# A rebuilt front, and the first 25 gate rows transposed by VectorE by way of DRAM, in a megakernel of attention and experts

## The chip, the cores and the metric

The kernel runs on one core of a Trainium2 chip. The metric is the device time of one execution in microseconds, the median over runs. The text uses the profile's short names: PE is TensorE, DVE is VectorE, ACT is ScalarE, POOL is GpSimd, SP is SyncE, whose queue issues most DMAs.

## What is computed

The reference, cut to what matters (x is 4 x 1024 x 512, all float32):

```python
# layer 0: attention with a conditioning row X1 per batch
Q2 = X2 @ Wq2 + bq2; K2 = X2 @ Wk2 + bk2; V = concat(X1e, X2) @ Wv + bv
A = softmax(Q2 @ K2.T * s) - alpha * softmax(Q1 @ K1.T * s)   # X1e is one row repeated: the second is uniform
x = x + A @ V
# layer 1: a channel mix with 16 experts chosen by a hash of the token
xprev = concat(shift_state, x[:, :-1]); dx = xprev - x
xk = x + dx * time_maa_k;  xr = x + dx * time_maa_r
e_idx = token_ids * 5099 % 16          # each expert takes at most 256 tokens, in order
h = square(relu(expert_in @ w_key));  y = h @ w_value      # per expert, rows of xk
x = x + sigmoid(xr @ w_recept.T) * y
```

## The kernel before

The kernel is written engine by engine, with semaphores placed by hand; each engine runs its instructions in the order in which they are written. Every float32 operand of a product is split into a rounded part (hi, by ACT) and its rest (lo, by DVE), and each product is three matmuls (`mm3`, L1159 to L1161).

**Front.** SP loads Wq2 and Wk2 in two halves of columns each (L349), then half of x of batch 0, the token ids, six small tensors that share the semaphore `ld_small` (L360; three of them are rows of 512 floats spread over 128 partitions), and the upper half of Wv. PE transposes the 32 blocks of both weights (L1169), then the first half of x (L1183), then makes M = Wq2 Wk2^T, one tile of 128 rows after the other, each over four chunks of the shared dimension. Beside it go the transposes of the conditioning rows (`cond4`, L1201, behind `ld_small`), their product with Wv (L1209, the row of cond), and the counts of tokens per expert (L1214 to L1217). DVE works out the tokens' slots: part beside the tiles of v (`slots_beside_value`), the rest in one piece (`token_slots`) in the second score tile.

**Batches.** For each of four batches PE transposes x in two halves (`transpose_x`), makes z = x M (`z_tiles`, four tiles per half of the queries), v (`v_tiles`, in the first score tile), and then works through eight score tiles of 128 queries. A tile s is: scores, the maximum (DVE, L826), the exponential (ACT, L534), a block transpose of the probabilities (DVE, L831), 16 small moves into PSUM (ACT and DVE), hi and lo, and the product with v one tile later (`values`). PE goes on to the next tile meanwhile.

**Gate rows.** There are 32 gate rows n of 128 tokens, LAG = 7 tiles behind the scores. DVE makes xr = x + (x_prev - x) mr in three steps (`shifted_rows`, L800, L802, L804; three late rows are POOL's). In tile n + 7 PE transposes the row in four 128x128 blocks (`transpose_xr`, L1291), ACT and DVE split it (`gate_split`), PE multiplies by w_recept^T (`gate_product`), ACT takes it out of PSUM and POOL scatters it to DRAM by slot. L = 25 is the first of the seven rows that fall after the last score tile.

**Experts.** 16 experts with loads, splits and two products each, in loops; the change does not touch them.

Lines that order the tile on DVE:

```python
if i and s + 2 >= LAG and s < NT - 2:
    shifted_rows(s + 2 - LAG)
if i:
    pv_evacuate(b, i - 1)
for g in range(2):
    p_lo_part(b, i, g)
```

Of the kernel before, what the change touches and what calls it, by code (L numbers as in the profile page):

```python
# [13 lines left out]
P = 128  # L14
# [4 lines left out]
def build(nc, A):  # L19
# [16 lines left out]
    LAG = 7  # L36
    ACT_MOVES = 12
# [8 lines left out]
    shift_dram = nc.dram_tensor("shifted", (B, P + 1, D), F32, kind="Internal").ap()  # L46
    crow_dram = nc.dram_tensor("cond_rows", (B, D), F32, kind="Internal").ap()
# [6 lines left out]
    with ExitStack() as ctx:  # L54
# [119 lines left out]

        ps = ctx.enter_context(nc.psum_tensor("ps", [P, 8, 512], F32))
        score_ps = ps[:, 0:2, :].rearrange("p a n -> p (a n)")
        row_ps = ps[:, 4, :]
        misc_ps = ps[:, 2, :]
        counts_ps = ps[:, 3, 0:B * E]
        total_ps = ps[:, 3, B * E:B * E + E]  # L180

        def tr_bank(n):
            return ps[:, n if n < TR0 else (0, 1, 4, 5)[(n - TR0) % 4], :]
# [17 lines left out]
        ld_wqk = [sem(f"ld_wqk{i}") for i in range(4)]  # L201
# [26 lines left out]
        g_stored = [sem(f"g_stored{i}") for i in range(5)]  # L228
        xr_pool, xr_pool_step, part_step = sem("xr_pool"), sem("xr_pool_step"), sem("part_step")
# [52 lines left out]

        def xr_row(n):
            return x_in[:, (2, 3, 0)[n - L], :] if n in POOL_GATES else xr[:, n % 2, :]
# [60 lines left out]
        def _(sp):  # L345
            x_in_flat = x_in[:].rearrange("p j d -> p (j d)")
            for i, sem_half in enumerate(ld_wqk):
                raw, name, h = (wq_raw, wk_raw)[i // 2], ("Wq2", "Wk2")[i // 2], i % 2 * (D // 2)
                sp.dma_start(raw[:, :, h:h + D // 2], A[name][:, h:h + D // 2].rearrange("(c p) e -> p c e", p=P)  # L349
                             ).then_inc(sem_half, 16)  # L350
# [25 lines left out]

            load_half(0, 1, TR(0, 3))
# [12 lines left out]

            for b in range(1, B):
                load_half(b, 1, TR(b, 3))
                if b < B - 1:
                    load_half(b + 1, 0, TR(b, 7))
                wait_x1(sp, b - 1, LATE - 1)
                wait_x1(sp, b - 1, J - 1)
                store_base(b - 1)
                load_row(b)
                if b < B - 1:

                    sp.wait_ge(xr_ok, J * b)
                    sp.wait_ge(xk_step, 3 * J * b)
                    sp.wait_ge(based, 16 * b)
                    load_residual(b + 1)
# [21 lines left out]

            sp.wait_ge(out_done, OUT(B - 1, 18) + 1)
            for u in range(UNITS):
                load_unit(0, u)
# [33 lines left out]
        def _(act):  # L463
# [10 lines left out]
            for k in range(2 * DC):  # L474
                tr_split(k, (wqT_hi, wkT_hi)[k // DC][:, k % DC, :])
# [8 lines left out]
            for k in range(DC):  # L484
                act.wait_ge(out_done, k + 1)
                hi(m_hi[:, k, :], out_bank(k), out_hi, scale=SCALE)

            def z_split(b, k0):
                for c in range(DC):
                    act.wait_ge(out_done, OUT(b, k0 + c) + 1)  # L490
# [27 lines left out]
            def batch(b):  # L518
                if b:
                    x_split(b, 0)  # L520
                x_split(b, 1)
# [116 lines left out]
        def _(dve):  # L638
# [12 lines left out]
            for k in range(2 * DC):  # L651
                dve.wait_ge(tr_hi, k + 1)
                lo((wqT_lo, wkT_lo)[k // DC][:, k % DC, :], tr_bank(k), (wqT_hi, wkT_hi)[k // DC][:, k % DC, :], tr_lo)
# [8 lines left out]
            x_split(0, 0)  # L662

            def m_split(k):
                dve.wait_ge(out_hi, k + 1)
                stt(m_lo[:, k, :], out_bank(k), SCALE, m_hi[:, k, :].bitcast(F32), ALU.mult, ALU.subtract
                    ).then_inc(out_free, 1)

            m_split(0)
# [5 lines left out]
            op.then_inc(u_ok, 1)  # L675
            dve.wait_ge(consts_ok, 1)
            link(ts(rest[:], alpha[:], -1.0, 1.0, ALU.mult, ALU.add))
            ts(mean_w[:], mean_w[:], alpha[:], None, ALU.mult).then_inc(mean_ok, 1)
            m_split(1)
# [6 lines left out]
            m_split(2)  # L686
# [4 lines left out]
            dve.wait_ge(misc_done, 1)  # L691
            nc.vector.tensor_copy(condT[:].rearrange("p c b -> p (c b)"), misc_ps[:, 0:DC * B]).then_inc(misc_ok, 1)
            m_split(3)
# [6 lines left out]

            dve.wait_ge(out_done, OUT0)
# [723 lines left out]
```

## Time and profile before

| | us |
|---|---|
| median of 3 runs | 1055.37 (1054.38 to 1055.66) |
| the profiled execution, its own time | 1053.85 |
| its span in the profile | 1052.1 |
| PE busy | 1030.3 |
| DVE busy | 705.7 |
| ACT busy | 549.1 |
| POOL busy | 519.0 |

The mean granted clock of PE is 0.999 of full speed. The profile is of one execution. Its page has busy times, 40 equal slices of the span, the DMA queues, the chain of work that ended last and the costliest groups. Views of the trace can be asked beside it: who waited for whom (a releaser is inferred from semaphores), groups by line, timelines of an engine, and DMA traffic in a window. Matmuls are pipelined: one reads longer than the step from one start to the next. Attention ends near 660 us, and the experts take the rest.

### The profile page before, as it was taken

The numbers are of one execution on the slowest core, as the hardware profiler recorded it, in microseconds if no ns is written. First come the engines' busy times: TensorE is split into PE (matmuls) and PEld (weight loads), VectorE is DVE, ScalarE is ACT, GpSimd is POOL, SyncE is SP. The second block draws the span as 40 slices with busy tenths as digits, with TensorE's granted clock in tenths as the row PEclk, the third lists the DMA queues.
The fourth block names the chain that finished last, engine by engine and source line by source line (L and its number), as shares of the span: only waits on it lengthen the run. The fifth ranks groups of instructions, "written<-read, shape, count | busy, mean of one in ns | idle before, by whom it ended". The sixth has DMA issues, their size and how long they took to land.

```text
span 1052.1 us, 15552 instructions
## 1 busy us (share of the span) xinstructions
PE 1030.3 (98%) x5370; PEld 876.9 (83%) x5370; DVE 705.7 (67%) x908; ACT 549.1 (52%) x964; POOL 519.0 (49%) x422
## 2 busy tenths in 40 slices
PE   7999999999999999999999999999999999999997
PEld 6777788888887888888888888789999999999996
DVE  5596476367466367566357476887888877888874
ACT  3335465345455235456335466466666656666553
POOL 0072456365355283454382657744445544455544
PEclk9999999999999999999999999999999999999999
DMA  8400013200132400132300331599999999999983
GB/s 311 179 32 1 21 41 116 115 1 21 39 132 82 149 11 11 41 121 81 129 12 11 107 134 41 190 254 259 270 238 251 278 243 270 263 245 256 262 226 40
DMA packets 140264, 144.15 MB, mean 137 GB/s; under 512 B 71720, under 2 KB 106536, under 8 KB 138168
## 3 DMA queue, kind: packets, MB, share of 16 engines
q1 hardware_dynamic: 129816, 116.22, 36.9%
q0 software_dynamic: 10400, 27.31, 10.5%
q8 instruction: 28, 0.46, 0.2%
q14 instruction: 20, 0.16, 0.1%
HBM read 108.86 MB, written 34.65 MB: 136 GB/s over the span
## 4 chain that ended last, share of the span: by engine, by line
PE 84%; DVE 2%; DMA 1%; issue 1%; POOL 0%; ACT 0%; SPq 0%; POOLq 0%; DVEq 0%; ACTq 0%
PE ps L1159 27%; PE ps L1161 27%; PE ps L1160 27%; PE ps L1291 1%; PE ps L1183 1%; DMA x_in<-in_x 1%; DMA xrow<-xk_slots 0%; DMA xk_slots<-xk,row_idx 0%; PE ps L1271 0%; DVE x_before L910 0%; POOL h_lo L1120 0%; SPq L420 0%; DVE pT_lo L649 0%; POOLq L54 0%; DVE xr L802 0%
## 5 line engine op out<-in xcount | busy, mean ns | idle before, releaser
L649 DVE TENSOR_TENSOR wu_lo<-w_raw,wu_hi 128x1024 fp32r<-128x1024 f32 x128 | 187.7, 1494 | 27.1 <-ACT wu_hi L465 26.3
L1120 POOL TENSOR_TENSOR h_lo<-hsq,h_hi 128x512 fp32r<-128x512 f32 x64 | 99.3, 1553 | 171.3 <-DVE hsq L937 171.3
L499 ACT ACTIVATE ps<-prob_t 32x256 f32<-32x256 f32 x368 | 139.3, 379 | 25.9 <-DVE prob_t L831 21.6
L1159 PE MATMUL ps<-xe_hi,wu_hi 128*128 128x256 f32 x512 | 144.9, 283 | 2.3 <-DVE xe_lo L885 2.3
L1161 PE MATMUL ps<-xe_hi,wu_lo 128*128 128x256 f32 x512 | 144.9, 283 | 0.0
L1160 PE MATMUL ps<-xe_lo,wu_hi 128*128 128x256 f32 x512 | 144.9, 283 | 0.0
L465 ACT ACTIVATE wu_hi<-w_raw 128x1024 fp32r<-128x1024 f32 x128 | 129.8, 1048 | 0.0
L534 ACT ACTIVATE prob<-ps,neg_max 128x1024 f32<-128x1024 f32 x32 | 35.7, 1117 | 158.7 <-DVE neg_max L826 158.7
L1159 PE MATMUL ps<-v_hi,pT_hi 128*128 128x512 f32 x256 | 101.9, 398 | 2.2 <-DVE pT_lo L649 2.0
L1159 PE MATMUL ps<-xT_hi,z_hi 128*128 128x512 f32 x256 | 102.2, 399 | 0.2 <-ACT prob L534 0.2
L604 ACT ACTIVATE relu<-ps 128x512 f32<-128x512 f32 x64 | 38.3, 599 | 122.5 <-PE ps L1161 122.5
L1159 PEld LDWEIGHTS ps<-xe_hi,wu_hi 128*128 128x128 f32 x512 | 98.2, 192 | 3.3 <-issue 2.7
L1159 PE MATMUL ps<-wu_hi,h_hi 128*128 128x512 f32 x256 | 99.9, 390 | 0.6 <-POOL h_lo L1120 0.6
L1161 PE MATMUL ps<-xT_hi,z_lo 128*128 128x512 f32 x256 | 99.9, 390 | 0.0
L1160 PE MATMUL ps<-wu_lo,h_hi 128*128 128x512 f32 x256 | 99.8, 390 | 0.0
L1161 PE MATMUL ps<-v_hi,pT_lo 128*128 128x512 f32 x256 | 99.8, 390 | 0.0
L1160 PE MATMUL ps<-v_lo,pT_hi 128*128 128x512 f32 x256 | 99.6, 389 | 0.0
L1161 PE MATMUL ps<-wu_hi,h_lo 128*128 128x512 f32 x256 | 99.6, 389 | 0.0
L1160 PE MATMUL ps<-xT_lo,z_hi 128*128 128x512 f32 x256 | 99.6, 389 | 0.0
L1160 PEld LDWEIGHTS ps<-xe_lo,wu_hi 128*128 128x128 f32 x512 | 98.2, 192 | 0.6
L1161 PEld LDWEIGHTS ps<-xe_hi,wu_lo 128*128 128x128 f32 x512 | 98.2, 192 | 0.0
L826 DVE TENSOR_REDUCE neg_max<-ps 128x1 f32<-128x1024 f32 x32 | 39.1, 1223 | 63.9 <-PE ps L1161 63.8
(184 smaller groups left out, 2371.5 us busy)
## 6 DMA issues: line engine op xcount, KB each, us to landing
w_raw<-in_L_cond_w_key SPq DMA_DIRECT2D x64, 512.0 KB, 7.5
w_raw<-in_L_cond_w_value SPq DMA_DIRECT2D x64, 512.0 KB, 5.5
g_row<-gate_slots SPq DMA_DIRECT2D x16, 514.0 KB, 5.7
x_in<-in_x SPq DMA_DIRECT2D x8, 1024.0 KB, 6.3
x<-in_x SPq DMA_DIRECT2D x4, 2048.0 KB, 8.4
out<-x SPq DMA_DIRECT2D x4, 2048.0 KB, 9.7
xrow<-xk_slots SPq DMA_DIRECT2D x64, 128.0 KB, 6.0
wv_raw<-in_L_cond_Wv SPq DMA_DIRECT2D x2, 1024.0 KB, 11.0
```

The source lines that it names most:

```text
L465: nc.scalar.activation(out, in_, func, bias=bias, scale=scale).then_inc(done, 1)
L499: op = nc.scalar.activation(out, in_, ACT.Copy)
L534: nc.scalar.activation(prob[:], score_ps, ACT.Exp, bias=neg_max[:, i:i + 1], accum_out=row_sum[:, i:i + 1]).then_inc(exp_done, 1)
L604: nc.scalar.activation(relu[:, g % 2, :], ps[:, 2 + g, :], ACT.Relu).then_inc(relu_ok, 1)
L649: tt(out, in_, hi_part.bitcast(F32), ALU.subtract).then_inc(done, 1)
L826: nc.vector.tensor_reduce(neg_max[:, i:i + 1], score_ps, AX.X, ALU.max, negate=True).then_inc(max_done, 1)
L1120: tt(h_lo[:, 2 * g:2 * g + 2, :].rearrange("p f n -> p (f n)"), hsq[:, g % 2, :], h_hi[:, 2 * g:2 * g + 2, :].rearrange("p f n -> p (f n)" ...
L1159: nc.tensor.matmul(out, l_hi, r_hi, start=start, stop=False)
L1160: nc.tensor.matmul(out, l_hi, r_lo, start=False, stop=False)
L1161: return nc.tensor.matmul(out, l_lo, r_hi, start=False, stop=stop)
L1183: op = nc.tensor.transpose(tr_bank(TR0 + DC * p + c)[:, t * P:(t + 1) * P], x_in[:, t, c * P:(c + 1) * P], ident[:])
L1291: op = nc.tensor.transpose(gate_t_bank(n)[:, c * P:(c + 1) * P], xr_row(n)[:, c * P:(c + 1) * P], ident[:])
```

## The change

It does five things.

1. The weights come in eight quarters, Wq2 and Wk2 in turn, each with its own semaphore. PE runs six transposes of the identity first (WARM), and builds M by chunk of the shared dimension (`m_part`), between the transposes of the quarters; the four tiles of M have a PSUM bank each. The transposes of cond stand ahead of the third part, the first half of x ahead of the fourth.
2. The second half of x of each batch is transposed after the first of the four z tiles (`z_tiles`), not ahead of them; in batch 0 the counts move behind z.
3. The slots are worked out in other pieces: spread over value tiles 1 to 7, a piece `spare_slots` in the second score tile, and the rest beside z of the second half (`slots_beside_z`).
4. Rows 0 to 24: DVE writes the row by chunk of every fourth column (`by_chunk`), SP stores it to DRAM (`gate_rows`) and loads it back in four loads so that each 32x32 block lies in its place, and one DVE block transpose into PSUM (`gate_transpose`) takes the place of PE's four transposes. The row is still made in tile n + 5, and is transposed in tile n + 6.
5. So that the products match, w_recept and rows 25 to 31 are transposed by PE from every fourth column (`gate_chunk`). The loads of units 1 to 7 of expert 0 stand behind row 24 on SP.

```diff
@@ sync
-                raw, name, h = (wq_raw, wk_raw)[i // 2], ("Wq2", "Wk2")[i // 2], i % 2 * (D // 2)
-                sp.dma_start(raw[:, :, h:h + D // 2], A[name][:, h:h + D // 2].rearrange("(c p) e -> p c e", p=P)
+                raw, name, h = (wq_raw, wk_raw)[i % 2], ("Wq2", "Wk2")[i % 2], i // 2 * P
+                sp.dma_start(raw[:, :, h:h + P], A[name][:, h:h + P].rearrange("(c p) e -> p c e", p=P)
...
+            def store_gate_row(n):
+                sp.wait_ge(xr_ok, n + 1)
+                sp.dma_start(xr_dram[n % 2], xr_row(n)).then_inc(xr_out, 16)
+
+            def load_gate_row(n):
+                sp.wait_ge(xr_out, 16 * (n + 1))
+                if n:
+                    sp.wait_ge(g_t_done, n)
+                rows = xr_dram[n % 2].rearrange("(s k) (a m) -> a k s m", k=32, a=4)
+                for a in range(4):
+                    sp.dma_start(xr_blocks[32 * a:32 * a + 32, :].rearrange("k (s m) -> k s m", m=P), rows[a]
+                                 ).then_inc(xr_in, 16)
...
+            for n in range(J - ROW_AHEAD - 1):
+                gate_row(n)
+            for b in range(1, B):
+                made = J * b - ROW_AHEAD
+                store_gate_row(made - 1)
+                load_half(b, 1, TR(b, 3))
+                load_gate_row(made - 1)
...
             sp.wait_ge(out_done, OUT(B - 1, 18) + 1)
-            for u in range(UNITS):
+            load_unit(0, 0)
+            gate_row(L - 1)
+
+            for u in range(1, UNITS):
                 load_unit(0, u)
@@ vector
+                part = xr_part[:]
...
-                tt(row, row, tile(b, j), ALU.add).then_inc(xr_ok, 1)
+                if n < L:
+                    tt(by_chunk(xr_row(n)), in_order(part), in_order(tile(b, j)), ALU.add).then_inc(xr_ok, 1)
+                else:
+                    tt(xr_row(n), part, tile(b, j), ALU.add).then_inc(xr_ok, 1)
+
+            def gate_transpose(n):
+                dve.wait_ge(xr_in, 64 * (n + 1))
+                nc.vector.transpose(gate_t_bank(n).rearrange("p (c s k) -> p s c k", c=DC, k=32),
+                                    xr_blocks.rearrange("p (s c i) -> p s c i", c=DC, i=32)).then_inc(g_t_done, 1)
...
+                    if s + 1 >= LAG and i < J - 1:
+                        gate_transpose(s + 1 - LAG)
                     if i:
                         pv_evacuate(b, i - 1)
...
                     if b == 0 and i == 1:
-                        token_slots()
+                        spare_slots()
@@ tensor
+            for k in range(WARM):
+                nc.tensor.transpose(m_bank(3)[:, 0:P], ident[:], ident[:])
...
+            def m_part(c):
+                pe.wait_ge(tr_lo, 2 * c + 2)
+                for t in range(DC):
+                    op = mm3(m_bank(t), wqT_hi[:, c, t * P:(t + 1) * P], wqT_lo[:, c, t * P:(t + 1) * P],
+                             wkT_hi[:, c, :], wkT_lo[:, c, :], c == 0, c == DC - 1)
...
                 for t in range(DC):
+                    if p == 0 and t == 1:
+                        transpose_x(b, 1, False)
...
-                    op = nc.tensor.transpose(wr_bank(g)[:, c * P:(c + 1) * P], wr_raw[:, c, g * P:(g + 1) * P],
-                                             ident[:])
+                    op = nc.tensor.transpose(wr_bank(g)[:, c * P:(c + 1) * P], gate_chunk(wr_raw[:, c, :], g), ident[:])
...
                 for i in range(J):
                     n = J * b + i - LAG
-                    if n >= 0:
-                        if i == 3:
-                            pe.wait_ge(row_ok, b + 1)
-                        transpose_xr(n)
                     scores(b, i)
```

How the instructions stand now is shown at three places. The line numbers of the changed kernel are its own.

The first is the start of PE's program. Before, all of both weights and half of x are transposed ahead of the product:

```order
L1169 MATMUL ps<-ident,wq_raw 128x128 x16
L1169 MATMUL ps<-ident,wk_raw 128x128 x16
L1183 MATMUL ps<-ident,x_in 128x128 x16
L1159 MATMUL ps<-wkT_hi,wqT_hi 128x512
L1160 MATMUL ps<-wkT_lo,wqT_hi 128x512
L1161 MATMUL ps<-wkT_hi,wqT_lo 128x512
```

And in the changed kernel:

```order
L1245 MATMUL ps<-ident 128x128 x6
L1254 MATMUL ps<-ident,wq_raw 128x128 x4
L1254 MATMUL ps<-ident,wk_raw 128x128 x4
L1254 MATMUL ps<-ident,wq_raw 128x128 x4
L1254 MATMUL ps<-ident,wk_raw 128x128 x4
L1238 MATMUL ps<-wkT_hi,wqT_hi 128x512
L1239 MATMUL ps<-wkT_lo,wqT_hi 128x512
L1240 MATMUL ps<-wkT_hi,wqT_lo 128x512
```

The product starts behind half of the weights; the other quarters follow between its parts.

The second is PE between the second and the third part of the product in the changed kernel, with the semaphores that each row waits for (`ld_small` is that of the six small loads):

```order
L1254 MATMUL ps<-ident,wq_raw 128x128 [waits tr_lo,ld_wqk6]
L1254 MATMUL ps<-ident,wq_raw 128x128 x3
L1254 MATMUL ps<-ident,wk_raw 128x128 [waits tr_lo,ld_wqk7]
L1254 MATMUL ps<-ident,wk_raw 128x128 x3
L1294 MATMUL ps<-ident,cond 128x4 [waits ld_small,tr_lo]
L1294 MATMUL ps<-ident,cond 128x4 x3
L1238 MATMUL ps<-wkT_hi,wqT_hi 128x512 [waits tr_lo]
```

The wait for the small loads now stands in the middle of the product; before, it stood after three quarters of it.

The third is DVE in a steady tile, the second of batch 1. Before:

```order
L826 TENSOR_REDUCE neg_max<-ps 128x1
L831 STREAM_TRANSPOSE prob_t<-prob 128x1024
L832 RECIPROCAL row_inv<-row_sum 128x1
L780 COPY ps<-prob_t 32x8x32 x4
L800 TENSOR_TENSOR xr<-x 128x512
L802 TENSOR_TENSOR xr<-xr,mr_row 128x512
L804 TENSOR_TENSOR xr<-xr,x 128x512
L766 SCALAR_TENSOR_TENSOR x<-ps,row_inv,x 128x512
L649 TENSOR_TENSOR pT_lo<-ps,pT_hi 128x512 x2
L649 TENSOR_TENSOR xrT_lo<-ps,xrT_hi 128x512
```

And in the changed kernel:

```order
L903 TENSOR_REDUCE neg_max<-ps 128x1
L908 STREAM_TRANSPOSE prob_t<-prob 128x1024
L909 RECIPROCAL row_inv<-row_sum 128x1
L843 COPY ps<-prob_t 32x8x32 x4
L863 TENSOR_TENSOR xr_part<-x 128x512
L865 TENSOR_TENSOR xr_part<-xr_part,mr_row 128x512
L874 TENSOR_TENSOR xr<-xr_part,x 128x4x32x4
L880 STREAM_TRANSPOSE ps<-xr 128x4x4x32
L825 SCALAR_TENSOR_TENSOR x<-ps,row_inv,x 128x512
L706 TENSOR_TENSOR pT_lo<-ps,pT_hi 128x512 x2
L706 TENSOR_TENSOR xrT_lo<-ps,xrT_hi 128x512
```

The block transpose of the row before (L880) is new; it waits for that row's four loads, with the evacuation and the pT_lo behind it.

## Rows read from the trace of the kernel before

**Rows 1.** The page: busy time, share of the span and instructions by engine.

```profile
PE 1030.3 (98%) x5370; PEld 876.9 (83%) x5370; DVE 705.7 (67%) x908; ACT 549.1 (52%) x964; POOL 519.0 (49%) x422
```

**Rows 2.** Waits of PE: who for whom, us in total, times, longest.

```profile
PE ps L1169 <- DMA wq_raw<-in_L_cond_Wq: 4.8, 1, 4.8
PE ps L1183 <- DMA x_in<-in_x: 2.4, 2, 1.5
...
PE ps L1159 <- DVE pT_lo L649: 2.0, 2, 1.8
PE ps L1159 <- DVE v_lo L649: 1.1, 1, 1.1
PE ps L1159 <- DVE z_lo L772: 0.7, 1, 0.7
```

**Rows 3.** The chain that ended last, batch 1: start us, us, what.

```profile
273.86 0.44 PE ps L1291 x4
...
288.01 0.44 PE ps L1291 x4
```

**Rows 4.** Timeline of DVE, tiles 8 and 9: start, us, instruction, [idle before].

```profile
225.38 1.66 DVE L804 TENSOR_TENSOR xr<-xr,x 128x512 f32<-128x512 f32 x1
...
229.46 1.25 DVE L831 STREAM_TRANSPOSE prob_t<-prob 128x1024 f32<-128x1024 f32 x1 [1.27 <-ACT prob L534]
...
233.98 0.69 DVE L804 TENSOR_TENSOR xr<-xr,x 128x512 f32<-128x512 f32 x1
...
239.73 1.23 DVE L826 TENSOR_REDUCE neg_max<-ps 128x1 f32<-128x1024 f32 x1 [1.67 <-PE ps L1161]
```

**Rows 5.** Timeline of DVE, front and batch 0.

```profile
18.56 0.68 DVE L673 SCALAR_TENSOR_TENSOR wk_bq<-wk_raw,bq_row 128x512 f32<-128x512 f32 x1
...
27.28 1.00 DVE L695 TENSOR_REDUCE tot<-onehot 128x64 f32<-128x512 f32 x1
...
88.22 0.18 DVE L742 SCALAR_TENSOR_TENSOR spare<-pos,spare 128x32 f32<-128x32 f32 x1
...
92.71 1.22 DVE L826 TENSOR_REDUCE neg_max<-ps 128x1 f32<-128x1024 f32 x1
```

**Rows 6.** DMAs of the tensor `shifted`, nine transfers, issue to landing.

```profile
DMA to landing us min/median/max: 2.4/3.4/6.1
```

**Rows 7.** Timeline of SP: one issue.

```profile
15.39 0.51 SPq L379 DMA_DIRECT2D wr_raw<-in_L_cond_w_recept  x1
```

**Rows 8.** Timeline of PE, the front.

```profile
4.75 3.64 PE L1169 MATMUL ps<-ident,wq_raw 128*128 128x128 f32 x16 [4.75 <-DMA wq_raw<-in_L_cond_Wq]
...
12.54 1.97 PE L1183 MATMUL ps<-ident,x_in 128*128 128x128 f32 x16 [1.46 <-DMA x_in<-in_x]
14.27 0.48 PE L1159 MATMUL ps<-wkT_hi,wqT_hi 128*128 128x512 f32 x1
...
25.93 3.60 PE L1209 MATMUL ps<-wv_raw,condT 128*4 128x512 f32 x8
...
31.85 0.48 PE L1159 MATMUL ps<-xT_hi,m_hi 128*128 128x512 f32 x1
...
42.87 0.39 PE L1159 MATMUL ps<-xT_hi,z_hi 128*128 128x512 f32 x1
```

**Rows 9.** DMA packets from 10.5 to 12, 12 to 13.5 and 13.5 to 15 us.

```profile
DMA packets 666, 0.30 MB, mean 200 GB/s; under 512 B 565, under 2 KB 565, under 8 KB 653
...
DMA packets 188, 0.27 MB, mean 181 GB/s; under 512 B 56, under 2 KB 56, under 8 KB 188
...
DMA packets 271, 0.51 MB, mean 340 GB/s; under 512 B 22, under 2 KB 22, under 8 KB 271
```

**Rows 10.** SP's queue, 0 to 4.5 and 22 to 26 us: packets, MB, share of 16 engines.

```profile
q1 hardware_dynamic: 805, 0.81, 53.5%
...
q1 hardware_dynamic: 624, 1.22, 82.9%
```

More of the change, by code:

```diff
@@ L678, in _ @@
             ts(mean_w[:], mean_w[:], alpha[:], None, ALU.mult).then_inc(mean_ok, 1)
-            m_split(1)
+            for k in range(DC):
+                m_split(k)
             dve.wait_ge(ld_tok, 16)
@@ L770, in z_split @@
                 for c in range(DC):
+                    if k0 == 0 and c == 1:
+                        x_split(b, 1)
                     dve.wait_ge(out_hi, HI(b, h0 + c) + 1)
@@ L795, in shifted_rows @@
                     dve.wait_ge(shift_in, 16 * (b + 1))
-                if n >= 2:
-                    dve.wait_ge(g_t_done, max(m for m in range(n) if (n - m) % 2 == 0 and m not in POOL_GATES) + 1)
                 before = x_before[:] if j == 0 else tile(b, j - 1)
-                row = xr_row(n)
-                tt(row, before, tile(b, j), ALU.subtract).then_inc(xr_sub, 1)
+                part = xr_part[:]
+                if k:
+                    dve.wait_ge(xr_ok, k)
+                tt(part, before, tile(b, j), ALU.subtract).then_inc(xr_sub, 1)
                 dve.wait_ge(xr_sub, k + 1)
-                tt(row, row, mr_row[:], ALU.mult).then_inc(xr_mul, 1)
-                dve.wait_ge(xr_mul, k + 1)
-                tt(row, row, tile(b, j), ALU.add).then_inc(xr_ok, 1)
+                tt(part, part, mr_row[:], ALU.mult).then_inc(xr_mul, 1)
+                if 0 < n < L:
+                    dve.wait_ge(xr_out, 16 * n)
+                elif n == L + 3:
+                    dve.wait_ge(xr_out, 16 * L)
+                elif n > L + 4:
+                    dve.wait_ge(g_t_done, n - 1)
+                dve.wait_ge(xr_mul, k + 1)
+                if n < L:
+                    tt(by_chunk(xr_row(n)), in_order(part), in_order(tile(b, j)), ALU.add).then_inc(xr_ok, 1)
[5 more added lines that the diff above has]
+                                    xr_blocks.rearrange("p (s c i) -> p s c i", c=DC, i=32)).then_inc(g_t_done, 1)
             def gate_split(n):
@@ L1205, in _ @@
-            pe.wait_ge(misc_ok, 1)
-            pe.wait_ge(out_free, 3)
+            for k in range(4):
+                transpose_w(k)
+            m_part(0)
+            transpose_w(4)
+            transpose_w(5)
+            m_part(1)
+            transpose_w(6)
+            transpose_w(7)
+            pe.wait_ge(tr_lo, 5)
+            pe.wait_ge(ld_small, 16 * 6)
+            for c in range(DC):
+                op = nc.tensor.transpose(misc_ps[:, c * B:(c + 1) * B], cond4[:, c * P:(c + 1) * P], ident[0:B, 0:B])
```

201 lines of the change are left out of this document (109 added, 92 removed).

## The prediction

> **What bounds the kernel now.** I read the page first, then who waited for whom on TensorE, then the timelines of the first 120 us and of one steady tile. On the page TensorE is busy for 98% of the span [rows 1]. Its list of waits [rows 2] names all that it lost before the experts: 4.8 us until the first weights land, 2.4 us in two waits for x (1.5 us in the front, 0.9 us at 338 us, ahead of batch 2), and in batch 0 about 3.8 us behind VectorE (pT_lo 2.0, v_lo 1.1, z_lo 0.7). Elsewhere in attention it has no idle time. So an instruction taken off TensorE there is worth its whole step, and a wait elsewhere costs nothing until TensorE has to stand for it.
>
> **The gate rows.** 25 rows lose four transposes on TensorE. Four of them take 0.44 us on the chain that ended last [rows 3]. 25 x 0.436 = **10.9 us**, all on the path. Rows 25 to 31 keep theirs.
>
> What replaces them must stay hidden. Per row VectorE gets one 128x512 block transpose: 1024 columns take 1.25 us [rows 4], so about 0.65 us. The last step of the row is now written with a stride. The nearest row is a reduction that reads with a stride: 1.00 us for 512 columns, against 1.22 us for 1024 contiguous ones, the maximum [rows 5]. So the step costs up to 0.4 us more, and at least nothing. VectorE is busy 67% of the time [rows 1], and in tile 9 (the second of batch 1) it still stands 1.67 us before the next maximum [rows 4].
>
> The trip through DRAM is the wait that is added. The nine transfers of another tensor that goes this way (four stores and four loads of 256 KB by GpSimd's queue, and 8 KB at the very start) landed 2.4 to 6.1 us after issue, median 3.4 [rows 6]; an issue on SP takes 0.51 us [rows 7]. One store and four loads make 0.5 + 3.4 + 4 x 0.5 + 3.4 = 9.3 us. A row is made one tile before it is transposed: 14.15 us now, from one group on the chain to the next [rows 3], and 13.7 without the group. The tightest place is row 3 (and rows 11 and 19): finished at 227.0, wanted after the next row's last step at 234.7 [rows 4]. That is 7.6 us, so VectorE would stand 1.7 us. Queued behind that wait on VectorE are the evacuation of a value tile, two pT_lo, one gate split and the maximum at 239.73. The maximum has 1.67 us to spare before 0.65 us of new work and the 0.44 us by which TensorE comes sooner, so it would be about 1.1 us late. The exponential behind it is done some 2.5 us after the maximum begins (1.22 and 1.27 [rows 4, 5]) and has the gate product and a value tile until TensorE wants it: 36 matmuls at z's 11.02 / 48 us [rows 8], 8.2 us. I cost it at nothing. If that cover were gone, it would be 1.1 us at three places.
>
> SP carries the new stores and loads. The two half loads of x and the store of 2 MB stand among them, but each comes at the start of a batch, when the next row is many microseconds off. Units 1 to 7 of expert 0 now wait for row 24. They are wanted only once attention is over, two tiles and more later. Nothing is charged.
>
> **x, batch 2.** One product of four (2.75 us) now stands between the value tile and the transposes of the second half of x, so the 0.9 us wait of [rows 2] goes: **0.9 us**.
>
> **Slots in batch 0.** The chain of index steps takes 88.22 to 92.71 on VectorE, while the third maximum stands behind it [rows 5]. In the changed order only a reduction and three steps stay there, 0.18 + 3 x 0.69 us and the gaps, 2.35 us. The softmax of that tile comes 2.1 us sooner, and of TensorE's 2.0 us for pT_lo some 0.35 is left. With the ranks spread over three value tiles the v_lo wait falls from 1.1 to about 0.55. The wait for z_lo does not fall: that chain moves by 1.9 us and TensorE by 2.2, so it grows by 0.3 to 1.0. Together 3.8 falls to 1.9: **1.9 us**. Bounds: nothing, if the wait only moves to z_lo, and 3.8 if all goes. The first indices are ready later, beside z of the same batch. GpSimd's first scatter waits for them; the base rows that VectorE needs next stand ahead of that scatter, and nothing of TensorE's waits for it.
>
> **The front.** Scores begin at 42.87 [rows 8]. From the transposes of cond on, TensorE will have half of the product with that small work (half of 11.66, 14.27 to 25.93), the 16 first transposes of x (12.54 to 14.27, 1.73), the row of cond with the counts and the other x transposes (25.93 to 31.85, 5.92) and z (11.02), all from [rows 8]: 24.5 us. So scores begin 24.5 us after the later of two things. One is TensorE itself. The first 512 KB landed at 4.75; at 29 ns per packet (below) half the weights land near 7 us, and two parts of the product and eight groups of transposes end near 14.7, or near 17 if the first part still runs at the spacing of the first 16 transposes (3.64 us, against 1.97 for the next 16 of x). The other is the small loads, which now stand ahead of the product's second half. They lie behind x in the queue, so they land after 12.54 [rows 8], and bq_row was read at 18.56 [rows 5]. Their 392 packets of 2 KB (three broadcast rows of 128, and eight) show 88 between 10.5 and 12 us and 132 up to 13.5; the last pass at about 14.5 [rows 9]. With 1.8 us to report, as x had, they land at 16.3.
>
> The weights in quarters have 512-byte runs in place of 1 KB, which no row shows. A 1 KB packet held an engine 47.8 ns (53.5% of 16 x 4.5 us by 805), a 2 KB packet 85 ns [rows 10]. A straight line gives 29 ns at 512 bytes: 4096 x 29 / 16 = 7.5 us for both weights against 6.1. So the small loads slip by 1.4 to 17.7, scores begin at 42.2, and the front gives **0.7 us**. The bounds are 2.9 us of gain (TensorE alone, 39.9) and 1.6 us of loss (small loads at 18.56 + 1.4). I take 0.7, since both neighbouring packets lie on that line.
>
> The Trainium skill ("DMA: Bandwidth & Descriptors", Specifications) puts the smallest transfer at line rate at 512 bytes. By that page the quarters cost nothing more, the front would give 2.1 us and the sum would be 1.4 us larger; the two rows above, with 343 GB/s at 1 KB and 386 at 2 KB, speak against it, and no run here yet shows 512 bytes.
>
> **Sum.** 10.9 + 1.9 + 0.9 + 0.7 = 14.4 us. From the profiled execution, 1053.85 us (span 1052.1 and 1.75 around it), that gives 1039.4. The median of the runs is 1055.37, 1.5 above it, so I predict **1041.0 us**. The experts begin sooner by the same amount, and are TensorE's from end to end.
>
> **Rivals.**
> - *Strided transposes are slow.* The weight columns of the gate (16 transposes) and the last seven rows (28) now read every fourth column. At twice the step, 44 x 0.109 = 4.8 us come back: 1045.8. For it: the strided reduction [rows 5] took 1.6 times as long per column. Against: it is another engine, and TensorE's transposes already take a step of 109 ns for 128 columns. Chance 0.12. The Trainium skill ("SBUF — State Buffer", Door 1: The DMA port swizzle) says that SBUF has lines of 16 bytes and that each access to a new line pays; a stride of four floats is such a line, and no row of TensorE here shows one.
> - *Little gained in the front and batch 0.* The 0.7 us turn into a loss of 1.6 and the waits behind VectorE only move: 14.4 - 2.3 - 1.9 = 10.2, 1045.2 at the worst, about 1043.5 in the middle. Chance 0.10.
> - *More gained.* The front gives 2.9 and batch 0 loses nothing: 14.4 + 2.2 + 1.9 = 18.5, 1036.9. Chance 0.10.
> - *Slower: the trip through DRAM is too long.* VectorE waits in order for each row. Once a trip exceeds the 13.7 us to the next transpose and the 5.7 us that the exponential can be late (8.2 less 2.5), 19.4 in all, every tile grows. At 20 us, 0.6 us per row eats 25 x 0.6 = 15 us, which is all of the gain; at 21 us, 1.6 x 25 = 40 less 14.4 makes it 26 us slower, 1081. For it: a landing of 6.1 us was seen, and transfers of 2 MB stand in the same queue. Against: 9.3 us is the sum by medians, and two landings of 6.1 make only 14.7. Chance 0.03.
>
> **How the numbers follow.** The forecast has 0.65. The range reaches from the larger gain to just short of the strided case: 1037 to 1045.5; outside it are the strided case, the slower one and a few surprises. The measurement tells apart 0.2%, or 2.1 us; all cases but the last are beyond it. Faster 0.95, same 0.02, slower 0.03.
>
> **What would show it.** Right: TensorE's group of gate transposes shrinks from 32 rows to 7; scores begin near 42; steady tiles take 13.7 us in place of 14.15; no wait of VectorE for the gate row of over 2 us; TensorE has no idle time after batch 0. The prediction is wrong if TensorE waits for the small loads past 20 us, if the seven kept groups take more than 0.44 us each, or if TensorE stands for pT_lo or the exponential in tiles with a gate row.

## The result, and the profile after

The changed kernel takes **1047.84 us**, the median of runs from 1044.56 to 1049.54; beside them the kernel before took 1055.16 (1054.38 to 1055.66). The ratio is 0.9929, 95% interval 0.9915 to 0.9944: 7.3 us faster where 14.4 were forecast, and 2.3 us above the range. The profiled execution of after took 1048.52 us, with a span of 1046.7 and a mean granted clock of 0.995, against 1053.85, 1052.1 and 0.999 before.

The page of after, busy time by engine, as [rows 1]:

```profile
PE 1023.7 (98%) x5276; PEld 870.9 (83%) x5276; DVE 731.3 (70%) x933; ACT 549.7 (53%) x964; POOL 519.2 (50%) x422
```

PE is 6.6 us less busy, and DVE 25.6 us busier. What PE waited for, as [rows 2] (who for whom, us in total, times, longest):

```profile
PE ps L1238 <- DVE xrT_lo L706: 3.3, 5, 1.4
...
PE ps L1294 <- DMA mr_row<-in_L_cond_time_maa_r: 2.5, 1, 2.5
PE ps L1238 <- DVE xe_lo L964: 2.3, 1, 2.3
PE ps L1238 <- DVE pT_lo L706: 1.5, 2, 1.1
PE ps L1254 <- DMA wq_raw<-in_L_cond_Wq: 1.0, 1, 1.0
PE ps L1238 <- DVE v_lo L706: 0.8, 1, 0.8
PE ps L1238 <- DVE z_lo L833: 0.6, 1, 0.6
```

The wait for x of batch 2 is gone, and pT_lo and v_lo in batch 0 are smaller. Three waits are new or larger: xrT_lo, the low part of the gate row, 3.3 us in five places; the small loads (mr_row is the last of them), 2.5 us; and pT_lo, 1.1 us in the last tile.

To see where the time went, follow six points in both traces, from the start of the span to the last product: the table below has the five stretches between them. Timeline of PE, after (start, us, instruction, [idle before]):

```profile
18.31 0.38 PE L1294 MATMUL ps<-ident,cond 4*128 4x4 f32 x4 [2.55 <-DMA mr_row<-in_L_cond_time_maa_r]
18.62 0.50 PE L1238 MATMUL ps<-wkT_hi,wqT_hi 128*128 128x512 f32 x1
...
20.22 0.63 PE L1240 MATMUL ps<-wkT_hi,wqT_lo 128*128 128x512 f32 x1
20.64 0.63 PE L1238 MATMUL ps<-wkT_hi,wqT_hi 128*128 128x512 f32 x1
...
23.07 1.91 PE L1279 MATMUL ps<-ident,x_in 128*128 128x128 f32 x16
...
44.60 0.48 PE L1238 MATMUL ps<-xT_hi,z_hi 128*128 128x512 f32 x1
...
239.85 0.50 PE L1238 MATMUL ps<-wrT_hi,xrT_hi 128*128 128x512 f32 x1 [1.35 <-DVE xrT_lo L706]
...
650.77 0.47 PE L1238 MATMUL ps<-v_hi,pT_hi 128*128 128x512 f32 x1 [1.15 <-DVE pT_lo L706]
...
678.49 0.55 PE L1238 MATMUL ps<-xe_hi,wu_hi 128*128 128x256 f32 x1 [2.31 <-DVE xe_lo L964]
...
1039.35 0.39 PE L1240 MATMUL ps<-wu_hi,h_lo 128*128 128x512 f32 x1
```

Timeline of DVE, after: tiles 8 and 9 (as [rows 4]), the maxima of two steady tiles, and the last tile:

```profile
223.19 1.57 DVE L863 TENSOR_TENSOR xr_part<-x_before,x 128x512 f32<-128x512 f32 x1
224.79 1.67 DVE L865 TENSOR_TENSOR xr_part<-xr_part,mr_row 128x512 f32<-128x512 f32 x1
226.56 2.01 DVE L874 TENSOR_TENSOR xr<-xr_part,x 128x512 f32<-128x512 f32 x1
228.40 1.20 DVE L903 TENSOR_REDUCE neg_max<-ps 128x1 f32<-128x1024 f32 x1
...
235.52 1.11 DVE L874 TENSOR_TENSOR xr<-xr_part,x 128x512 f32<-128x512 f32 x1
236.66 0.73 DVE L880 STREAM_TRANSPOSE ps<-xr 128x512 f32<-128x512 f32 x1
...
239.12 0.68 DVE L706 TENSOR_TENSOR xrT_lo<-ps,xrT_hi 128x512 fp32r<-128x512 f32 x1
239.72 1.21 DVE L903 TENSOR_REDUCE neg_max<-ps 128x1 f32<-128x1024 f32 x1
...
293.00 1.23 DVE L903 TENSOR_REDUCE neg_max<-ps 128x1 f32<-128x1024 f32 x1 [2.26 <-PE ps L1240]
...
306.69 1.23 DVE L903 TENSOR_REDUCE neg_max<-ps 128x1 f32<-128x1024 f32 x1 [2.22 <-PE ps L1240]
...
638.12 1.23 DVE L903 TENSOR_REDUCE neg_max<-ps 128x1 f32<-128x1024 f32 x1 [2.90 <-PE ps L1240]
...
644.34 2.52 DVE L863 TENSOR_TENSOR xr_part<-x 128x512 f32<-128x512 f32 x1
...
649.94 1.28 DVE L706 TENSOR_TENSOR pT_lo<-ps,pT_hi 128x512 fp32r<-128x512 f32 x2
...
657.55 0.75 DVE L825 SCALAR_TENSOR_TENSOR x<-ps,row_inv,x 128x512 f32<-128x512 f32 x1 [0.93 <-PE ps L1240]
```

The same points of before that were not shown yet, and the gate split of tile 9, timelines of DVE and of PE:

```profile
237.39 0.68 DVE L649 TENSOR_TENSOR xrT_lo<-ps,xrT_hi 128x512 fp32r<-128x512 f32 x1
...
646.34 1.23 DVE L826 TENSOR_REDUCE neg_max<-ps 128x1 f32<-128x1024 f32 x1 [3.03 <-PE ps L1161]
...
664.59 0.75 DVE L766 SCALAR_TENSOR_TENSOR x<-ps,row_inv,x 128x512 f32<-128x512 f32 x1 [0.79 <-PE ps L1161]
```

```profile
239.53 0.39 PE L1159 MATMUL ps<-wrT_hi,xrT_hi 128*128 128x512 f32 x1
...
685.34 0.36 PE L1159 MATMUL ps<-xe_hi,wu_hi 128*128 128x256 f32 x1 [2.28 <-DVE xe_lo L885]
...
1044.80 0.39 PE L1161 MATMUL ps<-wu_hi,h_lo 128*128 128x512 f32 x1
```

The differences of these starts account for the profiled executions to within 0.1 us:

| stretch | before | after | forecast | came |
|---|---|---|---|---|
| start to the first scores | 42.87 | 44.60 | -0.7 | +1.7 |
| first scores to the last maximum (attention) | 603.47 | 593.52 | -13.7 | -9.9 |
| last maximum to the last row of attention (L825) | 18.25 | 19.43 | 0 | +1.2 |
| from there to expert 0's first product | 20.75 | 20.94 | 0 | +0.2 |
| the experts | 359.46 | 360.86 | 0 | +1.4 |
| sum | | | -14.4 | -5.4 |

**Front.** The small loads let PE go on at 18.31, after 2.55 us of idle time. Then the third part of M is slow: 12 matmuls from 18.62 to 23.07, 4.45 us, where the twelve of the second part took 2.83 (from 11.90 to 14.73): 1.6 us more. The windows show why (us, PE busy and matmuls, granted clock, DMA share, GB/s), after:

```profile
19.00:20.00 1.00, 1.00 (x5) 0.74 0.22 86
20.00:21.00 1.00, 1.00 (x3) 0.50 0.10 31
21.00:22.00 1.00, 1.00 (x4) 0.50 0.00 0
22.00:23.00 1.00, 1.00 (x4) 0.55 0.00 0
...
675.00:685.00 10.00, 7.69 (x49) 0.83 0.58 135
```

The clock was 1.00 up to 19, and fell to 0.50 (1.2 of 2.4 GHz) right behind the idle time. The last line is the same thing ahead of the experts: idle for 2.31 us, then 0.83 on average. In the profiled execution of before the clock stayed at 1.00 behind an almost equal wait (2.28 us).

**Attention.** Of 13.7 us, 9.9 came. The gain itself is there: steady tiles are 13.69 us apart (293.00 to 306.69), 14.15 before. But PE waits for xrT_lo in five places: 3.3 us, and each wait reads some 0.16 us short, since a matmul reads 0.39 and its step is 0.23. At 239.85 the reason can be followed on DVE. The gate split (L706, 239.12) is the last thing that DVE does in tile 9. Ahead of it stand the row made at the end of tile 8 (223.19 to 228.40, beside POOL's sums), which holds up the maximum of tile 9, and then the strided step (1.11) and the new transpose (0.73). PE wants the split right behind the scores, at 238.34; it is done at 239.80. Before, it was done at 238.07 and PE came for it at 239.53, so there were 1.5 us of room. The row at the end of tile 8 stood there before the change too, and the maximum behind it began at 226.97; it begins at 228.40 now.

**Tail.** The steps of row 28 stand ahead of the last pT_lo on DVE. Their first one takes 2.52 us here; before, it took 1.60. Both stand beside an operation of POOL.

### The profile page after: what moved, and what is told of

It reads as the page before. It is cut to its first block, busy times and chain, and to the rows that moved or that the text cites. A ratio compares the mean times of both kernels' runs of the same rounds, so it can differ in the third digit from the quotient of the medians.

```text
span 1046.7 us, 15551 instructions
## 1 busy us (share of the span) xinstructions
PE 1023.7 (98%) x5276; PEld 870.9 (83%) x5276; DVE 731.3 (70%) x933; ACT 549.7 (53%) x964; POOL 519.2 (50%) x422
## 4 chain that ended last, share of the span: by engine, by line
PE 76%; DVE 8%; issue 3%; DMA 1%; ACT 1%; POOL 0%; SPq 0%; POOLq 0%; DVEq 0%; ACTq 0%
PE ps L1238 25%; PE ps L1240 25%; PE ps L1239 25%; DVE xr_part L865 1%; PE ps L1279 1%; DVE pT_lo L706 1%; DVE ps L843 1%; DVE xr_part L863 1%; DVE prob_t L908 1%; DVE neg_max L903 1%; DVE xrT_lo L706 1%; DVE ps L880 1%; DMA xrow<-xk_slots 0%; DVE x L825 0%; DMA xk_slots<-xk,row_idx 0%
## 5 line engine op out<-in xcount | busy, mean ns | idle before, releaser
L706 DVE TENSOR_TENSOR wu_lo<-w_raw,wu_hi 128x1024 fp32r<-128x1024 f32 x128 | 188.7, 1503 | 26.9 <-ACT wu_hi L521 26.3
L1238 PE MATMUL ps<-xT_hi,z_hi 128*128 128x512 f32 x256 | 99.9, 390 | 0.0
L1208 POOL DMA_INDIRECT out<-x,id_row x32 | 66.8, 2088 | 10.3 <-issue 6.8
```

The source lines that it names most:

```text
L706: tt(out, in_, hi_part.bitcast(F32), ALU.subtract).then_inc(done, 1)
L1208: pool.indirect_dma_start(out=out_rows, out_offset=bass.IndirectOffsetOnAxis(ap=id_row[:, par, t, 0:1].bitcast(U32), axis=0), in_=ry(par)[ ...
L1238: nc.tensor.matmul(out, l_hi, r_hi, start=start, stop=False)
```

## The experiments

Two theories on the shortfall: (A) in the front PE stands for the small loads and pays a second time through the granted clock; (B) the gate part keeps what the transposes cost, but gives some of it back because DVE's gate split is late. The table reads each run at the same two points.

| run | first scores | first scores to last maximum | median us |
|---|---|---|---|
| before | 42.87 | 603.5 | 1055.2 |
| after | 44.60 | 593.5 | 1047.84 |
| cond early | 42.32 | 593.7 | 1046.48 |
| filler at the small loads | 43.11 | 593.6 | 1048.35 |
| no stride in the row's last step | 43.43 | 592.2 | 1046.56 |
| row beside the value tiles | 43.81 | 590.3 | 1044.29 |
| gate transposes back on PE | 44.01 | 601.5 | 1054.15 |
| weights in halves | 42.07 | 593.5 | 1044.44 |
| three repairs together | 40.01 | 590.3 | 1039.60 |
| the same with two fillers | 40.34 | 590.3 | 1039.24 |
| before, filler ahead of the experts | 42.30 | 603.5 | 1053.50 |
| after, filler ahead of the experts | 44.05 | 593.5 | 1046.46 |
| repairs, halves, filler ahead of the experts | 40.73 | 590.3 | 1039.28 |

The points are read in each run's one profiled execution; the median is over all its executions. Where the attention code is the same, the middle column repeats to 0.2 us. The first one does not, since it hangs on DMA landings and on the clock.

### Is it the wait for the small loads?

```diff
+            sp.dma_start(cond4[:], A["cond"]).then_inc(ld_cond, 16)
             sp.dma_start(x_in_flat, x_v[0][:, half(0) * JH * D:(half(0) + 1) * JH * D]).then_inc(ld_x, 16)
...
-            pe.wait_ge(ld_small, 16 * 6)
+            pe.wait_ge(ld_cond, 16)
```

> The load of cond (8 KB) gets a semaphore of its own and goes ahead of x; the transposes of cond no longer wait for the other five small loads. Theory A (the front lost its gain because PE stood 2.5 us for the small loads at 18.3 us, and the granted clock then fell to 0.50 for some 3 us, which cost 1.7 us more): neither idle time nor fall, the third part of M takes about 2.7 us in place of 4.45, scores begin near 40.5 in place of 44.60 and the run is 3 to 4 us shorter than the changed kernel, near 1044. Rival (the wait only moves on to the row of cond or to z, which still need the other small loads): PE stands for mr_row or the row of cond later, scores begin at 42.9 or later, 1046 or more. Theory B (gate split on DVE) expects no change in the waits for xrT_lo, 3.3 us in all.

Measured: 1046.48 us (ratio to before 0.9917, 0.9893 to 0.994), scores at 42.32. Timeline of PE:

```profile
9.60 0.63 PE L1241 MATMUL ps<-wkT_hi,wqT_lo 128*128 128x512 f32 x1
...
17.63 0.41 PE L1295 MATMUL ps<-ident,cond 4*128 4x4 f32 x4
```

No wait stands before cond any more, and the third part of M ran at the full step. So the wait does not move on to z: the rival falls. But 1.8 us of the 4.1 expected did not come, because in this execution the *first* part of M ran at a step of 0.43 us from 8.6 to 12 (a matmul reads 0.63), where in after it ran at 0.23. What set that step is not shown: the granted clock reads 1.00 in these windows, and PE had been idle just before, waiting for the second quarter, for 0.92 us here and for 1.01 us in after. By the medians this run can't be told from after (1046.48 against 1047.84, with intervals that overlap); what it shows, it shows in the trace. The waits for xrT_lo were unchanged, 3.3 us, as theory B has it.

### The wait, or the clock behind it?

```diff
             pe.wait_ge(tr_lo, 5)
+            for k in range(24):
+                nc.tensor.transpose(misc_ps[:, 0:P], ident[:], ident[:])
             pe.wait_ge(ld_small, 16 * 6)
```

> 24 transposes of the identity into a spare bank (about 2.6 us of PE) stand ahead of the wait for the small loads; everything else is as in the changed kernel. Nothing arrives sooner. If the idle time only delays (no clock effect), scores begin at 44.6 as before. If the idle time costs a second time through the granted clock, the clock stays at 1.00 in 19 to 23 us, the third part of M takes 2.7 us and scores begin near 42.9, 1.7 us sooner; run about 1.7 us shorter, near 1046.

Measured: the clock stayed at 1.00 in every window from 18 to 24 us, the third part of M took 2.86 us (18.75 to 21.61), and scores began at 43.11, 1.5 us sooner. One of the windows, as above:

```profile
20.00:21.00 1.00, 1.00 (x6) 1.00 0.02 6
```

Nothing had arrived sooner: cond was transposed at 18.41. So the second cost is the clock's, and it goes away when PE is not idle. The median, 1048.35 us, did not fall with it; why is open. In the profiled execution the rows of expert 0 landed 5.45 us after issue (4.18 in after), PE waited 3.6 us for xe_lo in place of 2.3, and the experts began at 678.32 against 678.49. The trip of those rows through DRAM starts with the last row of attention, and took 20.6 to 22.2 us in the runs here, up to 1.6 us of spread that no edit aimed at.

### The stride, or the order on DVE?

```diff
-                    tt(by_chunk(xr_row(n)), in_order(part), in_order(tile(b, j)), ALU.add).then_inc(xr_ok, 1)
+                    tt(xr_row(n), part, tile(b, j), ALU.add).then_inc(xr_ok, 1)
```

> The third step of rows 0 to 24 writes the row contiguously, so the columns of xr meet those of w_recept in another order: the gate of these rows is another number, the work and every tile shape are the same. The step should take 0.69 us in place of 1.1. If the stride is what makes the gate split late, the waits of PE for xrT_lo fall from 3.3 us to about 1.3 (five places by 0.4 each), 2 us of gain; if it is the block transpose or the order on DVE, they stay near 3.

Measured: the step's mean fell from 1367 to 944 ns, and this wait remained:

```profile
PE ps L1238 <- DVE xrT_lo L706: 2.1, 3, 1.1
```

Attention was 1.3 us shorter. Without the stride a third to two fifths of the cost goes. That is no share of its own: the next run takes away more with the stride left in.

```diff
                             if b == 0:
                                 slots_beside_value(j)
+                            elif j in (2, 3, 4):
+                                shifted_rows(s + 2 - LAG, (j - 2,))
...
-                    if i == 0 and s + 2 >= LAG:
-                        shifted_rows(s + 2 - LAG)
```

Here the first tile's three steps stand one by one beside value tiles, ahead of the gate split of that tile.

> In the first tile of batches 1 to 3 (and of batch 0 where a row is made) the three steps of the gate row stand beside the value tiles 2, 3 and 4, not at the end of that DVE tile. Theory B (the first tile's row, slowed beside POOL to about 4.5 us, makes the maximum of the second tile late, and the gate split at the end of that tile is what PE waits for): the waits for xrT_lo fall from 3.3 us to about 1 and the run is about 2.3 us shorter, near 1045.5. Rival (DVE has no room in the value tiles): v_lo becomes late and PE waits there by as much.

Measured: 1044.29 us (0.99, 0.9878 to 0.9922). Waits of PE:

```profile
PE ps L1242 <- DVE xrT_lo L706: 0.8, 2, 0.6
PE ps L1242 <- DVE v_lo L706: 0.8, 1, 0.8
```

Attention was 3.2 us shorter, and v_lo did not grow. Theory B holds: the three waits in batches 1 to 3 that stand behind that row are gone (2.45 of the 3.3 us, some 2.9 with what the reading leaves out). Two others, in batch 0 (0.6) and near the end (0.23), are left. It is not the amount of DVE's work, which is the same here, stride included. In batch 1 the three steps still take 4.1 us beside POOL's sums, against 5.2 in after; but no maximum and no gate split stands behind them.

### What the gate part is worth

The gate part is undone alone; TensorE transposes rows 0 to 24 again.

```diff
-                    tt(by_chunk(xr_row(n)), in_order(part), in_order(tile(b, j)), ALU.add).then_inc(xr_ok, 1)
+                tt(xr_row(n), part, tile(b, j), ALU.add).then_inc(xr_ok, 1)
...
                     n = J * b + i - LAG
+                    if n >= 0:
+                        transpose_xr(n)
                     scores(b, i)
```

> The gate part alone is undone: rows 0 to 24 are written contiguously, stay in SBUF, and TensorE transposes each in four blocks ahead of the scores, as before the change; no store, load or block transpose by VectorE. Front, slots and the x order stay as changed. Theory B (the transposes are worth 25 x 0.44 = 10.9 us, of which 3.3 us of waits for xrT_lo, read some 0.16 us short each, are given back): no wait for xrT_lo, from the first scores to the last maximum 593.5 + 10.9 - 4.1 = 600.3 us, run near 1054.6, about the time of the kernel before. Rival (the gate part brought all of its 10.9 us and the shortfall is elsewhere): 604.4 us between these two points, run near 1058.5. Theory A on the front: scores begin between 43.4 and 44.6 as in the changed kernel.

Measured: 1054.15 us, ratio to before 0.9991 (0.9978 to 1.0003), no wait for xrT_lo, attention 601.53 us. Against after's 593.52 the gate part brings 8.0 us net; against 590.33 of the run above it could bring 11.2. The expectation of B was 600.3, the rival's 604.4; B is nearer. Most of the 1.2 us by which it is off comes from the edit: the w_recept columns still come from every fourth column, so these transposes read the row that way too, and are not quite those of before. From the chain that ended last, batch 1 (before: 0.44 [rows 3]):

```profile
287.74 0.47 PE ps L1367 x4
```

Over 25 rows that is some 0.8 us. Against TensorE transposes as they were before, the gate part is thus worth about 7.2 us as it stands and 10.4 with the row moved, by this estimate. The rest of the change, front, slots and x, brought 0.6 us by the medians, which can't be told from nothing: 1.9 us in attention (603.47 to 601.53; with the 0.8 of the strided reads, 2.7), and the front lost most of it.

### Quarters or halves

```diff
-                raw, name, h = (wq_raw, wk_raw)[i % 2], ("Wq2", "Wk2")[i % 2], i // 2 * P
+                raw, name, h = (wq_raw, wk_raw)[i % 2], ("Wq2", "Wk2")[i % 2], i // 2 * (D // 2)
```

> The weights come in halves (1 KB runs) as before the change, everything else as changed; the quarters' transposes wait for the half that holds them. By the measured 28.0 ns per 512-byte packet against 47.8 per 1 KB packet both weights take 6.1 us in place of 7.2, so the small loads land 1.1 us sooner, near 17.0 in place of 17.2 to 18.3, the first product begins later (near 8.5 to 9), and scores begin 0.5 to 1.1 us sooner. Rival (the size of the packets is free): small loads and scores as in the changed kernel.

Measured: 1044.44 us (0.9897, 0.9876 to 0.9918). The small loads were there when PE came for them at 17.37; there was neither a wait nor a fall behind it, and scores began at 42.07 although the first part of M started on the low step. When the small loads landed is not seen, since PE did not stand for them. Of the 2.5 us by which scores began sooner than in after, 0.9 is the earlier start on cond and 1.6 the fall that was not paid. Beside the packets, SP's timeline shows a second thing that the quarters cost. After, the last two of the eight loads of weights, and x:

```profile
4.25 1.05 SPq L378 DMA_DIRECT2D wq_raw<-in_L_cond_Wq  x1
5.34 1.55 SPq L378 DMA_DIRECT2D wk_raw<-in_L_cond_Wk  x1
6.93 0.67 SPq L380 DMA_DIRECT2D x_in<-in_x  x1
```

And with halves:

```profile
2.95 0.56 SPq L380 DMA_DIRECT2D x_in<-in_x  x1
```

The first six issues took 0.44 to 0.71 us, the last two 1.05 and 1.55, and x was issued 4 us later. From 4 to 5 us the queue moved 303 packets in after, where the microsecond before moved 632. How much of the landing each of the two costs, packets and issues, is not separated.

### Together

The early cond and the moved rows, and row 28 moved behind the last pT_lo:

```diff
-                    elif s == NT - 1:
-                        shifted_rows(L + 3)
...
                     for g in range(2):
                         p_lo_part(b, i, g)
+                    if s == NT - 1:
+                        shifted_rows(L + 3)
```

> The early load of cond, the row's steps beside the value tiles, and the three steps of row 28 moved behind the last pT_lo. If the three costs are separate they add: the front gives 2.3 us (scores near 42.3), the waits for xrT_lo 3.2 (590.3 us from the first scores to the last maximum), the wait of 1.15 us for the last pT_lo goes; 6.6 us in all, 1041.2. Rival (what the tail gains is lost again because expert 0 waits for its rows through DRAM, as in the run with the transposes as filler): 1042.5 to 1043.

Measured: **1039.60 us**, ratio to before 0.9853 (0.9832 to 0.9874). Attention took 590.3, scores began at 40.01, and pT_lo fell to this:

```profile
PE ps L1243 <- DVE xrT_lo L707: 0.8, 2, 0.6
...
PE ps L1243 <- DVE pT_lo L707: 0.3, 1, 0.3
```

From the last maximum (630.33) to the last row (648.61) it is 18.28 us, as before the change. The three costs are separate; the sum came out 1.6 us better than expected: the first part of M ran at the full step here, and scores began 2.3 us sooner than the 42.3 of the run with the early cond.

```diff
             for k in range(4):
+                if k == 2:
+                    for t in range(6):
+                        nc.tensor.transpose(m_bank(3)[:, 0:P], ident[:], ident[:])
                 transpose_w(k)
...
+            for k in range(24):
+                nc.tensor.transpose(p_bank(0)[:, 0:P], ident[:], ident[:])
             hidden(0, True)
```

> The same with two fillers of TensorE: six transposes of the identity between the first and the second quarter of the weights, and 24 in the wait for expert 0's first rows. If the granted clock falls because of these idle stretches, 1.00 holds at 675 to 685 us (1.4 us in the experts) and the first part of M runs at the step of 0.23 us per matmul (up to 1.8 us in the front): 1038 to 1040. Rival (the fillers only take time, or the clock falls anyway): no better than the run without them, 1041 to 1043.

Measured: **1039.24 us** (0.9853, 0.9834 to 0.9873). The clock stood at 1.00 all through, the experts took 359.5 us (669.76 to 1029.27) against 361.0 without the fillers, and scores began 0.3 us later. By the medians the two versions are the same (0.4 us apart). The filler ahead of the experts takes away what the clock cost there in the profiled execution. What the one between the quarters does is not shown: the first part of M ran at the full step without it too.

> The version with the early load of cond, the moved rows and the filler ahead of the experts, but with the weights in halves of 1 KB runs, and no filler between the quarters. Question: are the quarters worth anything once TensorE no longer waits for the small loads? In the run with halves the first product began at 8.64 us against 8.15 with quarters, and ran at half the clock until about 11. If the quarters help by their earlier start, scores begin 0.5 to 1.5 us later than 40.34 and the run is 1039.8 to 1040.8; if SP's longer issues of the quarters cost as much, scores begin near 40.3 and the run is 1039.2.

Measured: 1039.28 us, scores at 40.73. With the repairs in, quarters and halves are equal: the quarters' earlier start (scores 0.4 to 0.7 us sooner) is all that they bring, and it does not show in the time.

### Does the fall of the clock belong to the change?

The 24 transposes ahead of `hidden(0, True)` alone, in the kernel before and in the changed one.

> The kernel before with 24 transposes of the identity into a free bank in the wait for expert 0's first rows, and nothing else. The profiled execution of the kernel before kept the clock at 1.00 there, but its median lies 1.5 us above that execution. If the clock usually falls behind that wait in the kernel before as well, the median falls by 1 to 1.5 us, to about 1053.5, and the runs draw together; if it belongs to the changed kernel alone, the median stays at 1054.7 to 1055.2.

> The changed kernel with the same 24 transposes. The clock should stay at 1.00 at 675 to 685 us where it stood at 0.83, which is worth 1.4 us by the length of the experts (360.9 in place of 359.5 us): median near 1046.5 in place of 1047.8. Rival (the clock falls whatever stands in the wait, or the fillers delay expert 0): no gain, 1047.8 or more.

Measured: before 1053.50 us (0.9989, 0.9979 to 0.9998), after 1046.46 (0.9913, 0.9897 to 0.993): 1.4 us off each, though for the changed kernel the interval overlaps that without the filler. Its trace shows the same 1.4 us: the experts take 359.5 us in place of 360.9. Window of the changed kernel with filler, where after had 0.83:

```profile
675.00:685.00 10.00, 10.00 (x86) 1.00 0.59 133
```

So the 1.4 us that the experts lost between the two profiled executions is most likely no effect of the change: the median of the kernel before seems to hold it as well, and its profiled execution was one that did not pay it (no trace of before shows the fall itself). With the filler in both, the change is worth 7.0 us.

## Why the prediction was wrong

The sum was 14.4 us; the medians gave 7.3. Point by point:

- **The front: 0.7 of gain forecast, 1.7 of loss came.** The step that failed is "So the small loads slip by 1.4 to 17.7, scores begin at 42.2", at two places. The 24.5 us from there to the scores assumed the full clock; the third part of M cost 1.6 us more behind the idle time (from cond to scores it was 26.3 us, and 24.7 in the run with the early cond). And the landing, 18.3 in place of 17.7, was priced by the packets alone. The packets' price was right: 1174 of them held 45.6% of 16 engines for 4.5 us, 28.0 ns each, where 29 was estimated. But the eight loads were charged no time on SP, whose issue was read as 0.51 us [rows 7]; two of them took 1.05 and 1.55, and the queue ran half empty for a microsecond. The loads let PE go on at 17.2 to 19.4 in the runs that waited for them. The bound "TensorE alone, 39.9" was met in the runs without the wait, at 40.01, 40.34 and 40.73, but 42.32 with the early cond alone, where the first part of M ran slowly. It is not the sum of its own terms, though: 14.7 or 17 and 24.5 make 39.2 or 41.5. The Trainium skill ("DMA: Bandwidth & Descriptors", Specifications) would have had 512-byte packets at line rate; by the trace, 28.0 ns is 293 GB/s over 16 engines, against 343 and 386 at 1 and 2 KB, so the trace does not agree.
- **Gate transposes, 10.9 us: right as a gain, wrong as a net.** Repaired and then undone, they come to 11.2, some 10.4 without the strided reads. What failed is "I cost it at nothing": DVE's delay in tile 9 was followed to the maximum and the exponential, which indeed had cover. The gate split at the end of the same DVE tile has none: its product stands right behind the scores, and PE reaches it sooner once its own transposes are gone. DVE's added work was sized well (0.65 and up to 0.4 forecast, 0.73 and 0.41 came on the mean); only its deadline was missed. The prediction even named the three places, the second tiles of batches 1 to 3, but with the wrong result as the late one. Price: 3.2 us.
- **Slots 1.9 and x 0.9: nearly right.** From the first scores to the pair of pT_lo that starts at 112.34 us before and at 112.35 after, after takes 1.7 us less; x is not waited for any more. In the run with the gates back on PE, the two show as 1.9 us, and as 2.7 with the 0.8 that its strided reads cost; 2.8 was forecast.
- **The trip through DRAM: right.** The gate rows' loads landed in 1.8 to 4.7 us (median 2.0), and no wait of DVE for them shows in its list.
- **The tail was not priced: 1.2 us.** DVE's order there is the same as before, but the timing is new: row 28's first step, which took 1.60 us beside POOL before, took 2.52, and the last pT_lo was late by 1.15 us in place of 0.17.
- **Experts: 0 forecast, most likely right by the medians,** though the profiled execution shows 1.4.

Read in the profiled executions, 2.4 of the front, 3.2 of the gate and 1.2 of the tail make 6.8 us; the medians miss 7.1. That the two meet so closely is partly luck. The profiled executions themselves miss 9.0: 1.4 more in the experts, 0.2 in the trip ahead of them, and 0.6 in attention, where the waits for xrT_lo that the moved row leaves read 0.8. The rivals: strided transposes on TensorE are not slow. Eight of them on the chain that ended last, before and after:

```profile
660.93 0.87 PE ps L1291 x8
```

```profile
653.77 0.96 PE ps L1383 x8
```

That is 0.011 us each, 0.5 us over 44, not 4.8. "Little gained" was the right rival in kind, and even its worst end, 1045.2, was too low: it left the gate part whole, and the range, which stopped at 1045.5, with it.

## What to carry to other kernels

When work moves to an engine that has room on the average, list every result that this engine hands on in that stretch, with the time at which it is wanted, and check the one with the least room: it may be the last of the tile and not the one beside the insertion. A wait on the critical engine can cost more than its length, because the clock may fall behind it; where the wait can't be removed, spare matmuls in it kept the clock up at both places that were tried, and brought 1.4 us at one of them. And a load that is cut into more pieces is priced by its packets and by the issues on its queue, for itself and for all that is queued behind it.

## What the runs showed of the hardware

- **The granted clock after idle time.** Behind waits for the small loads of 1.99 us (no stride), 2.18 (row beside the value tiles) and 2.55 (after) it fell to 0.50 for some 3 us; behind one of 1.77 us (after with filler ahead of the experts) it did not, and in before it stayed at 1.00 behind 2.28 us; ahead of the experts it read 0.83 over 675 to 685 us behind waits of 1.95 (weights in halves) to 3.60 us (filler at the small loads). So the length of the wait alone does not tell it. The time of the same program varies with it: runs of after at a mean clock of 0.999 took 1044.56 us, at 0.995 1049.54.
- **A strided write on DVE.** The row's last step, which now puts neighbouring columns 32 floats apart, takes 1.11 us where the contiguous one took 0.69 [rows 4]; TensorE reading every fourth column lost 10%. The Trainium skill ("SBUF — State Buffer", Specifications) says that crossing to a new 16-byte line pays; both rows agree with that in direction, with very different sizes.
- **DVE beside POOL.** In after the three steps of a row took 5.2 us from 223.19 to 228.40 beside POOL's sums (1.56 and 1.61 us each there, 1.29 alone), and 2.6 us from 233.99 on, without them; before, they took 4.3 us beside the sums (222.71 to 226.97) and 2.1 without (232.53 to 234.67). The Trainium skill ("SBUF — State Buffer", Terms) says that the two engines share a port pair by a lock. That both slow down agrees with it; which of the steps waited for which is not shown by these rows.
- **Issue on SP.** In after, six loads of 256 KB were issued in 0.44 to 0.71 us each, the seventh and eighth in 1.05 and 1.55; in the run with the three repairs the eighth took 0.69. What they waited for is not shown.
